# Transformer block on eight cores: VectorE's order in rounds 0 and 1, and the place of one gate product in round 7

## The chip, the cores and the metric

The kernel runs on the 8 NeuronCores of one Trainium2 chip, without exchange between them. The metric is the device time in microseconds of the slowest core, median of the runs. Engines are called by their names: TensorE (PE in the rows), VectorE (DVE), ScalarE (ACT), GpSimd (POOL) and the DMA queue on SyncE (SP).

## The reference

Each of 8 batch entries has 100 tokens of width 256 in `x` and 361 context tokens of width 192. Four steps follow one another:

```python
x = x + tanh(g_xattn[0]) * cross_attention(layernorm(x), ctx)      # 8 heads of 64
x = x + tanh(g_ffn[0])   * gated_cell(layernorm(x))                # recurrence over the batch
x = x + tanh(g_xattn[1]) * perceiver_attention(ctx, layernorm(x))  # 4 heads, masked
x = x + tanh(g_ffn[1])   * mixture_of_experts(layernorm(x))        # 32 experts, top 4
```

The second step is what ties the entries together. Its cell runs over the 8 batch entries, one after the other:

```python
def step(c, xt):
    ft = sigmoid(xt @ wf.T + c @ uf.T + bf)
    it = sigmoid(xt @ wi.T + c @ ui.T + bi)
    gt = tanh(xt @ wc.T + c @ uc.T + bc)
    return ft * c + it * gt
```

The output takes the last cell and each entry's own tokens. So every core computes steps 1 and 2 for all 8 entries, and steps 3 and 4 for its own.

## The kernel before, in words

**Rounds.** The loop over `p` has 32 pairs of heads; `b, c = divmod(p, 4)`, so a round `b` is one batch entry with 4 pairs, c = 0 to 3. Every engine walks the same loop in a program of its own, and they meet on semaphores alone. Matmuls work on each value split into a high and a low part (`kT0H`, `kT0L`, `WgH`, `WgL`, ...): ScalarE copies the high part, VectorE or GpSimd subtracts for the low part, and three products stand for one.

**One pair.** TensorE computes the scores of two heads (`score0`, L598). VectorE takes their row maxima (`maximum`, `nmax`, 100x361 read from PSUM), ScalarE the exponentials with their sums (`exps`, `P`, `esum`), TensorE transposes them (`turn`, L565), ScalarE copies head 2p out of PSUM and VectorE head 2p+1 (`turned`, `PT`).

**End of a round (c = 3).** `values0(b)` (L577) multiplies all 8 heads' `PT` with the values `v`. VectorE's `sums_inverted(b)` takes the reciprocal of the 8 sums and spreads it over 512 columns (`spare`), TensorE transposes that (`("ot", b)`, L604 out of `spare`), ScalarE copies it, VectorE multiplies it into the values (`normalise`, `oT`), ScalarE copies the high part `oTh`, VectorE subtracts for the low part `oTl` (`out_low`), and TensorE multiplies by `Wo0` (`("wo", b)`, at c = 1 of the next round).

**Beside it.** The function `around0(p, place)` lists the other products of a pair, in front of the scores and behind them. Named `("k", b, c)` and `("v", b, i)` they are keys and values of entry b, `("xt", b)` turns the normalised tokens of entries b and b+1 (`XN`, made by `standardise_next`), `("xc", b)` turns the tokens and cell for the gates, `("gfi", b)` and `("gc", b)` are the gate products with the weights `Wg`: f and i together (512 columns), then c (256 columns). After the loop, `AFTER0` lists what remains of entries 6 and 7. Each product takes the next PSUM bank of a ring of three (banks 1, 6, 0), or one that is given, and waits until the last user of that bank has been copied out.

**The gates' weights.** Four pieces of 768 columns. For pieces 0 and 1 GpSimd first subtracts a row (`over_last`, `Wg_raw`), which waits for the normalised tokens of entry 3 (`xn0`, 4); much later it takes their low parts too. For pieces 2 and 3 ScalarE makes the high part (`gates_high`, `WgH`) and VectorE the low part (`gates_low`, `WgL`). `low_ct` is VectorE's low part of the context (`cTL`).

**Order.** Nothing reorders these programs: each engine executes its instructions as written. In rounds 0 and 1 the statistics of entries 2 and 3 (`stats`, three short instructions each) stand at c = 1 and c = 3 of round 0, and GpSimd raises each variance to the power of -1/2 (`power0`, `RS`) before VectorE can normalise.

Of the kernel before, what the change touches and what calls it, by code (L numbers as in the profile page):

```python
# [7 lines left out]
NB = 8  # L8
S = 100
SP = 112  # L10
D = 256
KD = D // 128
# [30 lines left out]
class Jobs:  # L43
# [30 lines left out]
    def emptied(self, key):  # L74
        return self.count[key]
# [8 lines left out]
def build(nc, x, consts_in, ctx, ctx_t, mask, rows, w0, wo0, wgate, wout, wlat, wctx, wo1, wrt, wmoe, out):  # L84
# [7 lines left out]
    with ExitStack() as stack, ExitStack() as early, ExitStack() as late:  # L92
# [22 lines left out]
        X = Xrows[0:S, :, :]  # L115
# [157 lines left out]
        def around0(p, place):  # L273

            b, c = divmod(p, H0 // 2)
            n = b + 1
            if b == 0:
                first = [[("v", 0, 0)], [("q", 0, 1), ("k", 0, 3), ("v", 1, 0)], [("k", 1, 1)], [("v", 0, 2)]]
                second = [[("v", 0, 1), ("k", 0, 2)], [("k", 1, 0), ("v", 1, 1)], [], [("ot", 0), ("k", 1, 2), ("v", 1, 2)]]
            elif b == 1:  # L280
                first = [[("k", 1, 3)], [("xt", 2), ("v", 2, 0), ("wo", 0)], [("q", 2, 0)], [("v", 2, 1)]]
                second = [[], [("k", 2, 0), ("k", 2, 1)], [("xc", 0)], [("gfi", 0), ("ot", 1)]]
            elif b == NB - 1:
                first = [[], [("wo", b - 1)], [("kv", 0), ("kv", 1)], [("ot", b)]]
                second = [[("k", b, 2), ("k", b, 3)], [("gc", b - 2), ("v", b, 2)], [("xc", b - 1)], []]
            else:
                even = b % 2 == 0
                first = [[], [("q", b, 1) if even else ("xt", n), ("v", b, 2), ("wo", b - 1)], [("k", n, 0), ("k", n, 1)], [("v", n, 1)]]
                second = [[("k", b, 2), ("k", b, 3)], [("gc", b - 2), ("v", n, 0)], [("xc", b - 1)] if even else [("q", n, 0), ("xc", b - 1)],
                          [("gfi", b - 1), ("ot", b)]]  # L290
                if b == 5:
                    second[0].append(("ct", 0))
                    first[1].insert(0, ("ct", 1))
                    first[2].append(("ct", 2))
            return (second if place else first)[c]

        BEFORE0 = [("xt", 0), ("k", 0, 0), ("q0", 0, 0)]
        FIRST0 = [("q0", 0, 1), ("k", 0, 1)]
        AFTER0 = [("gfi", NB - 2), ("gc", NB - 2), ("wo", NB - 1), ("kv", 2)] + [(n, NB - 1) for n in ("cl", "x1", "gfi", "gc", "xo")]

        def left_by(key):
            if key[0] == "v":
                return "dve" if key[2] == LT - 1 else "act"
            if key[0] in ("wo", "ct"):
                return "dve"
            return "act" if key[0] in ("ot", "gfi", "gc", "kv", "xo") else "both"

        J1 = Jobs([bank[i] for i in (4, 5, 0, 7, 6)], [bank[1], bank[6], bank[0]], [bank[i] for i in (2, 0, 6, 3, 1, 2, 4, 5, 3)],
                  [(key, left_by(key)) for key in BEFORE0 + FIRST0 + [k for p in range(HEADS0 // 2) for i in range(2) for k in around0(p, i)] + AFTER0], {"xc": bank[7]})
        SBANK = [bank[2], bank[3], bank[4], bank[5]]  # L310

# [228 lines left out]
        def _(pe):  # L540
# [68 lines left out]
            def gates(key, pieces):  # L609
# [3 lines left out]
                    m = product(J1.bank(key)[0:S, 0:n], [t[:, j, :] for t in xc], [t[:, j, lo:lo + n] for t in Wg], j == pieces[0], j == pieces[-1])  # L613
                return m

            def half_gates(name, pieces, source, start):

                lo, n = GATES[name]
# [10 lines left out]
            def beside(key):  # L629
# [73 lines left out]
                elif name == "gfi":  # L703
                    if b == 0:
                        pe.wait_ge(wg_split, 2 * KD)
                    if b < NB - 1:
                        emptied(("xc", b))
                        m = gates(key, range(2 * KD))
                    else:
                        m = half_gates(name, range(KD), "x1", False)  # L710
                elif name == "gc":
                    m = gates(key, range(2 * KD)) if b < NB - 1 else half_gates(name, range(KD), "x1", False)
                elif name == "ct":
# [242 lines left out]
        def _(act):  # L956
# [31 lines left out]
            def turned(g):  # L988
                act.wait_ge(ptd, g + 1)
                if g >= H0:  # L990
                    act.wait_ge(pvd, g // H0)
                copy(PT0[:, g % H0, :], SBANK[g % QUAD][:, 0:LT * S]).then_inc(pt_a, 1)
# [80 lines left out]
            for p in range(HEADS0 // 2):  # L1073
                b, c = divmod(p, H0 // 2)
                turned(2 * p)
                if p and p % (H0 // 2) == 0:
                    out_high(p // (H0 // 2) - 1)
                for key in around0(p, 0):
# [16 lines left out]
                    exps(2 * p + 5)  # L1095
                for key in later:
                    beside(key)
                if b == NB - 1 and c == 3:
                    weights_high(1)
                if p in (3, 4):  # L1100
                    gates_high(p - 1)
                if p == 5:
# [78 lines left out]
        def _(dve):  # L1181
# [192 lines left out]
            for p in range(HEADS0 // 2):  # L1374
# [2 lines left out]
                turned(2 * p + 1)  # L1377
                if c == 0 and b:
                    normalise(b - 1)
                if c == 3:  # L1380
                    sums_inverted(b)
                for key in around0(p, 0):
                    if key == ("wo", NB - 3):
                        weights_low(0)
# [15 lines left out]
                if c % 2 and p + 1 < HEADS0 // 2:  # L1400
                    for i in range(QUAD):
                        maximum(2 * p + 2 + i)
                if p == 0:

                    dve.wait_ge(tanh_g, 1)
# [23 lines left out]
                if c == 0 and b == 4:  # L1429
# [1 line left out]
                    for i in range(LT):  # L1431
                        m = dve.tensor_scalar(ctok[:, i, :], ctok[:, i, :], mvc[:, i, 0:1], rstdc[:, i:i + 1], ALU.subtract, ALU.mult)
                    m.then_inc(cnd, 1)
                if b == 0 and c in (1, 3):
                    dve.wait_ge(ld_xrest, 16)
                    n = 2 if c == 1 else 3
                    stats(X[:, n, :], 0, n, st0)
                if c == 3 and b == 0:
                    standardise_next(2)
                if c == 3 and b == 1:  # L1440
                    put_bias(1)
                    put_bias(2)
                if c == 1 and b == 2:
                    put_bias(3)
                if c == 3 and b + 2 < NB:
                    low_ct(b + 2)
                if c == 3 and b == 0:
                    standardise_next(3)
                if p in (4, 5):
                    gates_low(p - 2, p - 3)  # L1450

            normalise_last(0)
            normalise_last(1)
            out_low_last(0)
            out_low_last(1)
            weights_low(1)
            for key in AFTER0:
                if key == ("wo", NB - 1):
                    new_cell(NB - 2)
# [205 lines left out]
```

## Time and profile before

| | |
|---|---|
| median of 3 runs | 277.44 us (277.28 to 277.51) |
| profiled execution | 277.77 us |
| its longest span, core 1 | 276.0 us (the eight: 273.7 to 276.0) |
| TensorE busy | 256.3 us, 93% |
| VectorE busy | 194.2 us, 70% |
| ScalarE busy | 142.8 us, 52% |
| GpSimd busy | 64.6 us, 23% |
| chain that ended last | TensorE 77%, VectorE 9%, ScalarE 5% |

The span reaches from the first to the last instruction of a core; the device time has 1.77 us around it. All rows below are of core 1 where no other is named, the core with the longest span.

### The profile page before, as it was taken

How to read it: one execution, taken by the hardware profiler on the slowest of the kernel's cores; microseconds unless marked ns; L12 is line 12 of the kernel's file. 1: busy time of each engine (PE TensorE's matmuls, PEld its weight loads, DVE VectorE, ACT ScalarE, POOL GpSimd, SP SyncE). 2: the span in 40 equal slices, each digit the busy share in tenths (PEclk: the TensorE clock that was granted, in tenths of full speed). 3: DMA queues.
4: the chain of work that ended last, by engine and by line, in shares of the span. 5: the costliest groups of instructions: out<-in, count | busy, mean ns of one | idle time of the engine just before them, and what ended most of it. 6: DMA issues, size and time to landing. Idle time of an engine off the chain costs nothing.

```text
span 276.0 us, 5155 instructions; the slowest of 8 cores (273.7 to 276.0 us)
## 1 busy us (share of the span) xinstructions
PE 256.3 (93%) x1902; PEld 205.4 (74%) x1902; DVE 194.2 (70%) x447; ACT 142.8 (52%) x351; POOL 64.6 (23%) x77
## 2 busy tenths in 40 slices
PE   5899994989999999999999999997888999999995
PEld 2468783869988988888797988877766656777774
DVE  2798867895995983995886595483687656957640
ACT  1385664664466475176275655473363426575620
POOL 1143715440610420340080050060180200000000
PEclk9999999999999999999999999997999999999999
DMA  5999982001001001000000000019160095482200
GB/s 74 280 256 358 296 302 86 0 2 54 2 2 54 2 2 54 4 0 2 0 0 4 1 2 2 0 59 341 59 228 2 1 313 221 152 305 78 76 0 15
DMA packets 6480, 25.46 MB, mean 92 GB/s; under 512 B 1096, under 2 KB 2008, under 8 KB 5176
## 3 DMA queue, kind: packets, MB, share of 16 engines
q1 hardware_dynamic: 6456, 25.14, 28.6%
q8 instruction: 15, 0.25, 0.3%
q14 instruction: 9, 0.07, 0.1%
HBM read 25.04 MB, written 0.10 MB: 91 GB/s over the span
## 4 chain that ended last, share of the span: by engine, by line
PE 77%; DVE 9%; ACT 5%; DMA 3%; issue 3%; POOL 1%; SPq 0%; DVEq 0%; ACTq 0%; POOLq 0%
PE bank L554 13%; PE bank L556 12%; PE bank L555 12%; PE bank L577 7%; PE bank L920 6%; PE bank L598 6%; PE bank L565 4%; DMA cT<-in_ctx_t 3%; PE bank L604 2%; PE bank L676 2%; PE bank L675 2%; PE bank L663 1%; PE bank L664 1%; DVE oTl L1327 1%; PE bank L911 1%
## 5 line engine op out<-in xcount | busy, mean ns | idle before, releaser
L985 ACT ACTIVATE P<-bank,nmax 100x361 f32<-100x361 f32 x64 | 35.3, 565 | 37.6 <-DVE nmax L1245 37.6
L410 POOL TENSOR_TENSOR RS<-MV,nhalf 100x1 f32<-100x1 f32 x18 | 11.1, 617 | 123.9 <-DVE MV L1199 69.9
L1245 DVE TENSOR_REDUCE nmax<-bank 100x1 f32<-100x361 f32 x64 | 29.7, 524 | 1.5 <-PE bank L598 1.5
L1251 DVE COPY PT<-bank 128x300 f32<-128x300 f32 x32 | 14.8, 463 | 18.8 <-PE bank L565 18.7
L1352 DVE TENSOR_TENSOR wL<-w_raw,wH 128x1024 fp32r<-128x1024 f32 x18 | 22.0, 1250 | 7.7 <-ACT wH L961 7.7
L565 PE MATMUL bank<-ident,P 100*128 100x100 f32 x192 | 22.0, 249 | 0.1
L1210 DVE TENSOR_TENSOR kT0L<-bank,kT0H 128x362 fp32r<-128x362 f32 x32 | 16.2, 530 | 7.4 <-ACT kT0H L961 7.1
L577 PE MATMUL bank<-PT,v 128*64 128x100 f32 (+1 forms) x384 | 19.9, 263 | 0.7 <-DVE v L1279 0.7
L565 PEld LDWEIGHTS bank<-ident,P 100*128 100x128 f32 x192 | 19.2, 140 | 1.7 <-ACT P L985 0.3
L577 PEld LDWEIGHTS bank<-PT,v 128*64 128x64 f32 (+1 forms) x384 | 18.2, 145 | 2.6 <-issue 1.5
L554 PE MATMUL bank<-WgH,xcH 128*100 128x512 f32 (+1 forms) x56 | 20.0, 357 | 0.0
L556 PE MATMUL bank<-WgH,xcL 128*100 128x512 f32 (+1 forms) x56 | 18.9, 338 | 0.0
L555 PE MATMUL bank<-WgL,xcH 128*100 128x512 f32 (+1 forms) x56 | 18.8, 336 | 0.0
L961 ACT ACTIVATE wH<-w_raw 128x1024 fp32r<-128x1024 f32 x18 | 18.5, 1058 | 0.0
L920 PE MATMUL bank<-w_raw,PTs 128*100 128x256 f32 x72 | 16.8, 379 | 0.0
L961 ACT ACTIVATE kT0H<-bank 128x362 fp32r<-128x362 f32 x32 | 14.2, 475 | 2.9 <-PE bank L664 2.8
L554 PE MATMUL bank<-wH,oTh 128*100 128x512 f32 x34 | 14.9, 438 | 0.0
L920 PEld LDWEIGHTS bank<-w_raw,PTs 128*100 128x100 f32 x72 | 11.8, 166 | 3.5
L961 ACT ACTIVATE PT<-bank 128x300 f32<-128x300 f32 x32 | 13.8, 432 | 0.2 <-PE bank L565 0.2
L556 PE MATMUL bank<-wH,oTl 128*100 128x512 f32 x34 | 13.4, 393 | 0.0
L555 PE MATMUL bank<-wL,oTh 128*100 128x512 f32 x34 | 13.3, 392 | 0.0
L985 ACT ACTIVATION_READ_ACCUMULATOR P<-bank,nmax 100x1 f32 x64 | 13.1, 205 | 0.0
(266 smaller groups left out, 690.6 us busy)
## 6 DMA issues: line engine op xcount, KB each, us to landing
w_raw<-in_wmoe SPq DMA_DIRECT2D x5, 1536.0 KB, 8.2
w_raw<-in_wmoe SPq DMA_DIRECT2D x4, 1024.0 KB, 9.3
cT<-in_ctx_t SPq DMA_DIRECT2D x8, 362.0 KB, 5.7
w_raw<-in_wmoe SPq DMA_DIRECT2D x4, 512.0 KB, 3.9
Wg_raw<-in_wgate SPq DMA_DIRECT2D x1, 1536.0 KB, 13.7
w_raw<-in_w SPq DMA_DIRECT2D x4, 256.0 KB, 8.1
Wlat<-in_wlat SPq DMA_DIRECT2D x1, 768.0 KB, 11.3
X<-in_x SPq DMA_DIRECT2D x1, 672.0 KB, 11.2
```

What stands on the lines that cost most here:

```text
L554: pe.matmul(dst, w[0], v[0], start=start, stop=False)
L555: pe.matmul(dst, w[0], v[1], start=False, stop=False)
L556: return pe.matmul(dst, w[1], v[0], start=False, stop=stop)
L565: m = pe.transpose(SBANK[g % QUAD][:, i * S:(i + 1) * S], P[:, g % QUAD, i * 128:(i + 1) * 128], ident[0:S, 0:S])
L577: m = pe.matmul(bank[7][e * DH:(e + 1) * DH, c * S:(c + 1) * S], v0[0:k, b % 2, i, h * DH:(h + 1) * DH], PT0[0:k, h, i * S:(i + 1) * S], s ...
L598: m = pe.matmul(SBANK[(2 * p + e) % QUAD][0:S, 0:LE], q[i][half], k[j][half], start=n == 0, stop=n == 2)
L920: m = pe.matmul(TOTAL[0:S, 0:D], PTs[:, g % 2, i * S:(i + 1) * S], w[:, i * D:(i + 1) * D], start=g == i == 0, stop=g == NGROUPS - 1 and i ...
L961: return act.activation(dst, src, ACT.Copy, scale=scale)
L985: act.activation(P[:, g % QUAD, 0:L], SBANK[g % QUAD][0:S, 0:L], ACT.Exp, bias=nmax[:, g:g + 1], accum_out=esum[:, g:g + 1]).then_inc(expd, 1)
L1210: return dve.tensor_tensor(dst, src, hi.bitcast(F), ALU.subtract)
L1245: dve.tensor_reduce(nmax[:, g:g + 1], SBANK[g % QUAD][0:S, 0:L], AX.X, ALU.max, negate=True).then_inc(maxed, 1)
L1352: dve.tensor_tensor(wL[n % HALVES][:, :, :], chunks(part(g, p), KD), wH[n % HALVES][:, :, :].bitcast(F), ALU.subtract).then_inc(w_low, 1)
```

## The change

The edits, place by place:

- VectorE, round 0: the statistics of entry 3 move from c = 3 to c = 1, beside those of entry 2. At c = 3 the two normalisations and `low_ct(2)` now stand in front of `("k", 1, 2)` and `("v", 1, 2)`.
- VectorE, c = 3 of all rounds: `sums_inverted(b)` moves from the front of the pair to behind the four maxima, and `low_ct(b + 2)` follows it at once.
- VectorE: the low parts of the gates' pieces 2 and 3 move from the ends of pairs 4 and 5 to the ends of pairs 3 and 4.
- Round 7, TensorE: `("gfi", 6)` moves from behind the values of round 7 to between the last transposes and `("ot", 7)`. It gets an order of its own (`gates_by_parts`): the eight products that need only the high part `xcH` first, then the four with `xcL`. It takes a bank of the ring; `("gc", 6)` takes bank 2, and bank 0 falls out of the list of the last banks. Also there, `weights_high(1)` (ScalarE) and `weights_low(1)` (VectorE), a piece of the experts' weights, move ahead.

```diff
-                first = [[], [("wo", b - 1)], [("kv", 0), ("kv", 1)], [("ot", b)]]
+                first = [[], [("wo", b - 1)], [("kv", 0), ("kv", 1)], [("gfi", b - 1), ("ot", b)]]
...
-        AFTER0 = [("gfi", NB - 2), ("gc", NB - 2), ("wo", NB - 1), ("kv", 2)] + [(n, NB - 1) for n in ("cl", "x1", "gfi", "gc", "xo")]
+        AFTER0 = [("gc", NB - 2), ("wo", NB - 1), ("kv", 2)] + [(n, NB - 1) for n in ("cl", "x1", "gfi", "gc", "xo")]
...
+            def gates_by_parts(key):
+
+                lo, n = GATES[key[0]]
+                dst = J1.bank(key)[0:S, 0:n]
+                pe.wait_ge(h1, J1.high[("xc", key[1])])
+                for j in range(2 * KD):
+                    pe.matmul(dst, xc[0][:, j, :], Wg[0][:, j, lo:lo + n], start=j == 0, stop=False)
+                    pe.matmul(dst, xc[0][:, j, :], Wg[1][:, j, lo:lo + n], start=False, stop=False)
+                emptied(("xc", key[1]))
+                for j in range(2 * KD):
+                    m = pe.matmul(dst, xc[1][:, j, :], Wg[0][:, j, lo:lo + n], start=False, stop=j == 2 * KD - 1)
                 return m
...
                 turned(2 * p)
+                if c == 3 and b == NB - 1:
+                    weights_high(1)
...
-                if b == NB - 1 and c == 3:
-                    weights_high(1)
...
-                if c == 3:
-                    sums_inverted(b)
...
                     for i in range(QUAD):
                         maximum(2 * p + 2 + i)
+                if c == 3:
+                    sums_inverted(b)
+                if c == 3 and b == 0:
+                    standardise_next(2)
+                    standardise_next(3)
+                if c == 3 and b + 2 < NB:
+                    low_ct(b + 2)
...
-                if b == 0 and c in (1, 3):
+                if b == 0 and c == 1:
                     dve.wait_ge(ld_xrest, 16)
-                    n = 2 if c == 1 else 3
-                    stats(X[:, n, :], 0, n, st0)
-                if c == 3 and b == 0:
-                    standardise_next(2)
+                    for n in (2, 3):
+                        stats(X[:, n, :], 0, n, st0)
...
-                if c == 3 and b + 2 < NB:
-                    low_ct(b + 2)
-                if c == 3 and b == 0:
-                    standardise_next(3)
-                if p in (4, 5):
-                    gates_low(p - 2, p - 3)
-
+                if p in (3, 4):
+                    gates_low(p - 1, p - 2)
+
+            weights_low(1)
             normalise_last(0)
             normalise_last(1)
             out_low_last(0)
             out_low_last(1)
-            weights_low(1)
```

VectorE in round 0, from the copies of pair 3 to the first low part of round 1, before the change (`v` 105x512 first is `("v", 0, 2)`, then `("v", 1, 2)`):

```order
L1251 COPY PT<-bank 128x300
L1256 RECIPROCAL esum<-esum 100x8
L1257 COPY spare<-esum 100x512
L1279 COPY v<-bank 105x512
L1245 TENSOR_REDUCE nmax<-bank 100x1 x4
L1210 TENSOR_TENSOR kT0L<-bank,kT0H 128x362
L1279 COPY v<-bank 105x512
L1196 BN_STATS bn<-X 100x6
L1197 BN_AGGR MV<-bn 100x2
L1203 TENSOR_SCALAR MV<-MV 100x1
L1206 TENSOR_SCALAR XN<-X,MV,RS 100x256
L1232 TENSOR_TENSOR cTL<-cT,cTH 128x724
```

And the same place now:

```order
L1264 COPY PT<-bank 128x300
L1292 COPY v<-bank 105x512
L1258 TENSOR_REDUCE nmax<-bank 100x1 x4
L1269 RECIPROCAL esum<-esum 100x8
L1270 COPY spare<-esum 100x512
L1219 TENSOR_SCALAR XN<-X,MV,RS 100x256 x2
L1245 TENSOR_TENSOR cTL<-cT,cTH 128x724
L1223 TENSOR_TENSOR kT0L<-bank,kT0H 128x362
L1292 COPY v<-bank 105x512
L1353 TENSOR_TENSOR WgL<-Wg_raw,WgH 128x768
L1264 COPY PT<-bank 128x300
```

The spread of the sums (`spare`) moved from in front of `v` and the maxima to behind them, both `XN` and `cTL` moved ahead of round 1's `kT0L` and `v`, and a `WgL` now stands behind that `v` where none stood.

TensorE at the end of round 7 before the change, from the last transposes on (`spare` is `("ot", 7)`, `PT,v` the values, `WgH,xcH` 100x512 the start of `("gfi", 6)`):

```order
L565 MATMUL bank<-ident,P 128x100 x6
L604 MATMUL bank<-ident,spare 128x100 x4
L577 MATMUL bank<-PT,v 64x100 x24
L554 MATMUL bank<-WgH,xcH 100x512
L555 MATMUL bank<-WgL,xcH 100x512
L556 MATMUL bank<-WgH,xcL 100x512
```

And now:

```order
L565 MATMUL bank<-ident,P 128x100 x6
L622 MATMUL bank<-WgH,xcH 100x512
L623 MATMUL bank<-WgL,xcH 100x512
L622 MATMUL bank<-WgH,xcH 100x512
L623 MATMUL bank<-WgL,xcH 100x512
L622 MATMUL bank<-WgH,xcH 100x512
L623 MATMUL bank<-WgL,xcH 100x512
L622 MATMUL bank<-WgH,xcH 100x512
L623 MATMUL bank<-WgL,xcH 100x512
L626 MATMUL bank<-WgH,xcL 100x512 x4
L604 MATMUL bank<-ident,spare 128x100 x4
L577 MATMUL bank<-PT,v 64x100 x24
```

The whole f and i product stands ahead of `("ot", 7)`, its four low products last; what is not shown behind the values is the c product and `("wo", 7)`, in the same order as before.

## Rows read from the trace of the kernel before

A row of a timeline has the start in us, the time taken in us, engine, line, operation, what it writes and reads, and in brackets the idle time of its engine just before it and what ended that. A row of a window has its bounds in us, its length, the busy time (and number of instructions) of PE, PEld, DVE, ACT and POOL, the granted TensorE clock as a share of 2.4 GHz, the share of the DMA engines and their GB/s.

**Rows 1.** Spans and mean granted TensorE clock of the cores.

```profile
core 7: 275.1 us, clock 0.994
```

**Rows 2.** Window of core 1 over rounds 2 to 6.

```profile
64.00:182.00 118.00, 117.21 (x1005) 101.46 (x1004) 89.65 (x215) 63.72 (x179) 27.54 (x38) 1.00 0.03 10
```

**Rows 3.** Timeline of TensorE in rounds 0 and 1: its three long waits.

```profile
34.08 2.30 PE L577 MATMUL bank<-PT,v 128*64 128x100 f32 x48 [0.67 <-DVE v L1279]
...
42.52 0.53 PE L639 MATMUL bank<-ident,XN 100*128 100x100 f32 x4 [1.74 <-DVE XN L1206]
...
46.69 0.33 PE L554 MATMUL bank<-Wo0H,oTh 128*100 128x256 f32 x1 [2.46 <-DVE oTl L1327]
```

**Rows 4.** Timeline of VectorE in rounds 0 and 1.

```profile
31.11 0.54 DVE L1210 TENSOR_TENSOR kT0L<-bank,kT0H 128x362 fp32r<-128x362 f32 x1 [0.75 <-ACT kT0H L961]
...
32.17 1.25 DVE L1257 COPY spare<-esum 100x512 f32<-100x512 f32 x1
33.34 0.68 DVE L1279 COPY v<-bank 105x512 f32<-105x512 f32 x1
33.95 1.84 DVE L1245 TENSOR_REDUCE nmax<-bank 100x1 f32<-100x361 f32 x4
...
38.93 0.69 DVE L1279 COPY v<-bank 105x512 f32<-105x512 f32 x1
...
41.96 0.41 DVE L1206 TENSOR_SCALAR XN<-X,MV,RS 100x256 f32<-100x256 f32 x1 [0.45 <-POOL RS L410]
42.28 0.46 DVE L1251 COPY PT<-bank 128x300 f32<-128x300 f32 x1
...
44.65 1.89 DVE L1327 TENSOR_TENSOR oTl<-oT,oTh 128x400 fp32r<-128x400 f32 x1
...
53.95 0.95 DVE L1340 TENSOR_TENSOR WgL<-Wg_raw,WgH 128x768 fp32r<-128x768 f32 x1
```

**Rows 5.** Timeline of GpSimd in rounds 0 and 1.

```profile
30.75 2.40 POOL L484 TENSOR_TENSOR Wo0L<-w_raw,Wo0H 128x1024 fp32r<-128x1024 f32 x1
...
42.51 3.60 POOL L467 TENSOR_TENSOR Wg_raw<-Wg_raw,w_raw 128x768 f32<-128x768 f32 x2 [0.59 <-DVE XN L1206]
...
54.28 4.10 POOL L511 TENSOR_TENSOR WgL<-Wg_raw,WgH 128x768 fp32r<-128x768 f32 x2 [1.19 <-ACT WgH L961]
```

**Rows 6.** Timeline of ScalarE at the end of round 0.

```profile
38.13 0.84 ACT L961 ACTIVATE WgH<-Wg_raw 128x768 fp32r<-128x768 f32 x1
```

**Rows 7.** Timeline of TensorE at the end of round 7.

```profile
187.69 0.53 PE L604 MATMUL bank<-ident,spare 100*128 100x100 f32 x4 [1.93 <-DVE spare L1257]
188.15 3.83 PE L577 MATMUL bank<-PT,v 128*64 128x100 f32 x48
191.91 0.54 PE L554 MATMUL bank<-WgH,xcH 128*100 128x512 f32 x1
...
194.83 0.28 PE L554 MATMUL bank<-WgH,xcH 128*100 128x256 f32 x1
```

**Rows 8.** Timeline of VectorE at the end of round 7.

```profile
186.02 0.57 DVE L1210 TENSOR_TENSOR xcL<-bank,xcH 128x400 fp32r<-128x400 f32 x1 [1.12 <-ACT xcH L961]
...
187.12 0.43 DVE L1257 COPY spare<-esum 100x512 f32<-100x512 f32 x1
...
192.90 0.65 DVE L1316 TENSOR_TENSOR oTl<-oT,oTh 128x200 fp32r<-128x200 f32 x2 [0.17 <-ACT oTh L961]
193.47 1.22 DVE L1352 TENSOR_TENSOR wL<-w_raw,wH 128x1024 fp32r<-128x1024 f32 x1
```

**Rows 9.** Timeline of TensorE: the values product of round 1.

```profile
57.91 2.29 PE L577 MATMUL bank<-PT,v 128*64 128x100 f32 x48
```

**Rows 10.** Window of core 1 in round 7.

```profile
190.00:192.00 2.00, 2.00 (x25) 1.76 (x22) 0.00 (x0) 0.00 (x0) 0.00 (x0) 0.50 1.04 320
```

**Rows 11.** Core 7: timeline of TensorE in round 0.

```profile
34.41 2.29 PE L577 MATMUL bank<-PT,v 128*64 128x100 f32 x48 [0.99 <-DVE v L1279]
```

**Rows 12.** Core 7: window in round 1.

```profile
48.00:50.00 2.00, 2.00 (x12) 1.69 (x12) 1.80 (x5) 0.00 (x0) 0.00 (x0) 0.50 0.00 0
```

More of the change, by code:

```diff
@@ L306, in left_by @@
             return "act" if key[0] in ("ot", "gfi", "gc", "kv", "xo") else "both"
-        J1 = Jobs([bank[i] for i in (4, 5, 0, 7, 6)], [bank[1], bank[6], bank[0]], [bank[i] for i in (2, 0, 6, 3, 1, 2, 4, 5, 3)],
+        J1 = Jobs([bank[i] for i in (4, 5, 0, 7, 6)], [bank[1], bank[6], bank[0]], [bank[i] for i in (2, 6, 3, 1, 2, 4, 5, 3)],
                   [(key, left_by(key)) for key in BEFORE0 + FIRST0 + [k for p in range(HEADS0 // 2) for i in range(2) for k in around0(p, i)] + AFTER0], {"xc": bank[7]})
@@ L614, in gates @@
                 return m
+            def gates_by_parts(key):
[8 more added lines that the diff above has]
+                    m = pe.matmul(dst, xc[1][:, j, :], Wg[0][:, j, lo:lo + n], start=False, stop=j == 2 * KD - 1)
+                return m
             def half_gates(name, pieces, source, start):
@@ L705, in beside @@
                         pe.wait_ge(wg_split, 2 * KD)
-                    if b < NB - 1:
+                    if b < NB - 2:
                         emptied(("xc", b))
@@ L709, in beside @@
                     else:
-                        m = half_gates(name, range(KD), "x1", False)
+                        m = gates_by_parts(key) if b == NB - 2 else half_gates(name, range(KD), "x1", False)
                 elif name == "gc":
```

## The prediction

> **What bounds the kernel now.** The spans come first, since the metric is the slowest core. That is core 1 with 276.0 us; core 7 follows with 275.1 [rows 1]. The window over rounds 2 to 6 comes next: TensorE is busy for 117.21 of 118.00 us at full clock [rows 2]. There only less work for TensorE would help, and the change removes none, so its reordering in those rounds can only cost. What can be gained lies where TensorE stands still: in rounds 0 and 1, and at the end of round 7.
>
> The timeline of TensorE in rounds 0 and 1 shows three waits [rows 3]: 0.67 us in front of the values of round 0, on VectorE's copy of `v`; 1.74 us in front of the transposes of `XN`, on the normalisation of entry 3; 2.46 us in front of `("wo", 0)`, on `oTl`. Together 4.87 us, all released by VectorE. In round 7 it waits 1.93 us on VectorE's `spare` in front of `("ot", 7)`, and then does the values in 3.83 us [rows 7], where those of round 1 took 2.29 [rows 9]. The window inside says why: the granted clock is 0.50, so 1.2 GHz [rows 10]. On this core the clock fell behind that idle stretch.
>
> The profiled execution took 277.77 us, 1.77 more than the span of core 1, and 0.33 more than the median of 277.44. I make the sum against 277.77 and take the 0.33 off at the end.
>
> **First wait, 0.67 us.** VectorE copied `v` at 33.34 since `spare` stood ahead: that took 1.25 us from 32.17 on [rows 4], where the same copy took 0.43 in round 7 [rows 8], and it ended at 33.42, just behind GpSimd's `Wo0L`, which ran until 30.75 + 2.40 = 33.15 [rows 5]. Now `v` goes first, at about 32.2, and is done by 32.9. TensorE is ready for the values at 34.08 - 0.67 = 33.41. Gain 0.67. The added statistics at c = 1 cost nothing: VectorE idled 0.75 us there in front of `kT0L`, on ScalarE [rows 4]. Without this cover they would cost at most their own time, which is below one `XN` and one `PT` together, 0.9 us.
>
> **Second wait, 1.74 us.** Behind `v` come the maxima (1.84 us [rows 4]), to 34.8. The reciprocal and an undisturbed `spare` (0.43 and about 0.2) end at 35.4. The transposes of `spare` are wanted behind the values, at 33.41 + 2.2 = 35.6 (a values product at full clock, worked out below): 0.2 us of slack. Then two `XN` of 0.41 [rows 4], to about 36.2. TensorE wants them at 42.52 - 1.74 - 0.67 = 40.1. Gain 1.74, with 3.9 us to spare.
>
> **Third wait, 2.46 us.** TensorE would now be ready for `("wo", 0)` at 46.69 - 4.87 = 41.8. When is `oTl` there? This is the place where the change turns against itself. `XN` of entry 3 releases GpSimd's two `over_last` (3.60 us for both [rows 5]), 6 us earlier than before, and a `WgL` of 0.95 us [rows 4] now stands in VectorE's queue ahead of the copy of `PT`, of `oT` and of `oTl`. Both work out of SBUF only. What that does the old trace shows once: `oTl` started at 44.65 while GpSimd ran from 42.51 to 46.11, and took 1.89 us, to 46.54, that is 0.43 behind GpSimd's end [rows 4, 5]; in round 7 two halves of it took 0.65 together [rows 8]. So I count such a VectorE operation as held until the GpSimd instruction is over.
>
> GpSimd could begin at 36.2, but `cTL` follows `XN` at once (about 0.9, as `WgL`) and has gone first. In the old trace GpSimd's pair at 54.28, begun under a running `WgL` that ended at 54.90, took 4.10 us instead of 3.60 [rows 4, 5]. So the two run from about 37.0 to 38.8 and from there to 40.6. VectorE comes to the new `WgL` when the second `v` is copied: 38.93 - 0.67 + 0.69 = 38.95 [rows 4]. Its high part is there, at 38.13 + 0.84 - 0.67 = 38.3 [rows 6]. The second `over_last` has then just begun, and `WgL` ends about 0.8 behind it, at 41.4. From the start of `PT` to the start of `oTl` it was 44.65 - 42.28 = 2.37 us [rows 4]; `oTl` undisturbed takes 0.6; TensorE started 0.15 behind its end. That gives 41.4 + 2.37 + 0.6 + 0.15 = 44.5, against 46.69. Of 4.87 us some 2.6 are waited again, and 2.2 are gained in these two rounds.
>
> The Trainium skill speaks against this edit in SBUF — State Buffer, section Who interferes with whom: a VectorE instruction with two SBUF inputs contends with a GpSimd instruction that reads SBUF, and whichever was issued first blocks the other for its whole length. By that rule `WgL` waits for the second `over_last`, as I have counted; without it `WgL` would end at 39.9 and the gain be 3.7 us. The stretched `oTl` of 1.89 us agrees with it.
>
> Behind that the old order returns: the second `WgL` (0.95) stands where the first stood, and the one at 53.95 is gone from a place where ScalarE is waited for. So nothing is added or gained there. In rounds 1 to 6 the spread of the sums is wanted behind the values (2.2 us) and the f and i product (2.9 us, from 191.91 to 194.83 [rows 7]), so 5.1 us behind the scores. VectorE then has at most two maxima, 0.9 us, and 0.65 us for the sums in front. Cost nothing, slack 3.5 us.
>
> **Round 7.** TensorE's last transposes end at 187.69 - 1.93 = 185.76. `xcH` is there when VectorE starts on it, at 186.02 [rows 8]; `xcL` ends at 186.59, long before the eight high products are through. The banks that the product and `("ot", 7)` take were emptied in earlier pairs, and `("gc", 6)` waits for none. So the product runs from 186.05 on, for 2.92 us [rows 7], and fills 1.64 of the 1.93 us. It ends at 188.97, and `spare` is there at 187.55 [rows 8]. The transposes take 0.46 as before, from 187.69 to 188.15. With 0.3 us of idleness I expect the clock to stay at 2.4 GHz, so that the values take what they did in round 1: 3.83 - 2.29 = 1.54 us less, and 2.22 us until the next product starts, not the 3.76 from 188.15 to 191.91. Together 3.18: the c product would start at 188.97 + 0.46 + 2.22 = 191.65 and not 194.83.
>
> Behind it `("wo", 7)` is new in its closeness to the values: only the c product (half the columns, 1.46 us) covers VectorE and ScalarE, which ended `oTl` at 193.55, 1.64 behind the values' end at 191.91. Its first half is enough to start, and that is 0.3 earlier: 1.3. I cost this at 0 and at most 0.2. `wL` (1.22 us [rows 8]) now lies between 187.55 and the values' end, where VectorE has nothing else, and no more in front of the new cell. DMA issues hang on the products' count and only come earlier.
>
> **Sum.** 2.2 + 3.2 = 5.4 us: 277.77 - 5.4 = 272.4, less 0.33: **272.0**. Core 1 then ends at 270.6. Core 7 had waited 0.99 us for `v`, not 0.67 [rows 11], and lost its clock in round 1, 0.50 in the window from 48 to 50 us [rows 12], where core 1 kept it. If that stays away (0.5 to 1.0 us), it ends at 275.1 - 2.5 - 0.5 to 1.0 - 1.64 = 270.0 to 270.5, beside core 1.
>
> **Rivals.** Times are against 277.44.
> - *VectorE slips between the two `over_last`.* The two come within 0.2 us of each other (38.8 and 38.95). Then `WgL` ends at 39.9, the gain is 3.7 + 3.2: 270.5. For it: a small error in my starts. Chance 0.17.
> - *The clock falls all the same*, in the 2.6 us still idle at 42 to 44, or in round 7. Core 7 fell behind the same waits [rows 12]; core 1 did not, with 1.74 and 2.46 us. One fall costs 1.54: 273.5. Chance 0.20.
> - *Rounds 0 and 1 give nothing*: what is early is waited for again further on, since `oTl` and then `PT`, `XN`'s low part and the maxima all hang on VectorE. Only 3.2 is left: 274.2. Against it: VectorE's own queue gets shorter by the contention that is gone. Chance 0.09.
> - *Slower.* The spread of the sums comes too late for `("ot", b)`. It costs from 3.5 us of lateness on in six rounds, and must reach 3.5 + 5.9 / 6 = 4.5 us to make the kernel slower, 278.0 or more. Only a GpSimd instruction in front of `spare` could hold it, of 1.8 to 2.4 us, and none of these lies there in each round. Chance 0.03.
> - *No change within 0.2%* (0.55 us, about what a measurement can tell): 0.01.
>
> The forecast has 0.50, from 271.3 to 272.6. For 8 in 10 the range goes from the first rival, 270.2, to the third, 274.3. Faster 0.96, same 0.01, slower 0.03.
>
> **What would show it.** Right: the wait on `v` and that on `XN` are gone from TensorE's timeline; in front of `("wo", 0)` 2 to 3 us remain, released by `oTl`; the new `WgL` takes over 2 us; `over_last` starts at 36 to 37; TensorE's idle time in front of the f and i product of round 7 is 0.3 us, and the values there take 2.3 us at clock 1.0. Wrong: a `WgL` of 0.95 in round 0, a clock of 0.50 anywhere in 42 to 50 or 186 to 192, a wait in front of `("ot", 0)` or `("wo", 7)`.

## The result, and the profile after

The changed kernel takes 271.09 us (270.62 to 287.86, 4 runs) against 277.36 (277.24 to 277.51, 4 runs) before; the ratio is 0.9768 with a 95% interval of 0.9749 to 0.9787. The run of 287.86, in which two cores had a mean granted clock of 0.89, is left out of the ratio, as such runs are from the times further down, and without it the median is 270.87. The forecast was 272.0, its range 270.2 to 274.3. The profiled execution took 271.31 us, and its longest span is that of core 0, 269.4 us, where core 1 had 276.0 before; the eight lie between 267.6 and 269.4. All rows of after are of core 0. From the page: the span, the busy times, and the granted clock in 40 slices.

```profile
span 269.4 us, 5156 instructions; the slowest of 8 cores (267.6 to 269.4 us)
PE 255.3 (95%) x1902; PEld 204.2 (76%) x1902; DVE 191.1 (71%) x447; ACT 142.5 (53%) x351; POOL 64.7 (24%) x77
PEclk9999999999999999999999999999999999999999
```

TensorE's timeline in rounds 0 and 1, against [rows 3]:

```profile
34.01 2.30 PE L577 MATMUL bank<-PT,v 128*64 128x100 f32 x48
36.23 0.56 PE L604 MATMUL bank<-ident,spare 100*128 100x100 f32 x4
...
40.53 0.51 PE L652 MATMUL bank<-ident,XN 100*128 100x100 f32 x4
...
43.40 0.34 PE L554 MATMUL bank<-Wo0H,oTh 128*100 128x256 f32 x1 [1.17 <-DVE oTl L1340]
...
53.01 0.41 PE L598 MATMUL bank<-kT0H,qT0H 64*100 64x362 f32 x2 [0.71 <-DVE qT0L L1301]
...
53.96 0.41 PE L598 MATMUL bank<-kT0H,qT0H 64*100 64x362 f32 x2 [0.21 <-DVE PT L1264]
```

The wait on `v` and that on `XN` are gone, on all eight cores. In front of `("wo", 0)` 1.17 us are left of 2.46, not the 2.6 of the forecast. From the values of round 0 to `("wo", 0)` it was 46.69 - 34.08 = 12.61 us [rows 3], and is now 43.40 - 34.01 = 9.39. With the 0.67 in front of the values that makes 3.9 us gained on core 1's timeline, where the forecast had 2.2. VectorE on the same stretch, against [rows 4]:

```profile
32.95 0.69 DVE L1292 COPY v<-bank 105x512 f32<-105x512 f32 x1 [0.26 <-PE bank L689]
33.62 1.85 DVE L1258 TENSOR_REDUCE nmax<-bank 100x1 f32<-100x361 f32 x4
...
35.62 0.43 DVE L1270 COPY spare<-esum 100x512 f32<-100x512 f32 x1
35.96 0.73 DVE L1219 TENSOR_SCALAR XN<-X,MV,RS 100x256 f32<-100x256 f32 x2
36.61 0.91 DVE L1245 TENSOR_TENSOR cTL<-cT,cTH 128x724 fp32r<-128x724 f32 x1
...
38.85 0.69 DVE L1292 COPY v<-bank 105x512 f32<-105x512 f32 x1
39.46 0.95 DVE L1353 TENSOR_TENSOR WgL<-Wg_raw,WgH 128x768 fp32r<-128x768 f32 x1
40.33 0.46 DVE L1264 COPY PT<-bank 128x300 f32<-128x300 f32 x1
...
42.68 0.56 DVE L1340 TENSOR_TENSOR oTl<-oT,oTh 128x400 fp32r<-128x400 f32 x1
```

`v` goes first, `spare` takes 0.43 us and not 1.25, `XN` is ready at 36.7. The decisive row is `WgL`: 0.95 us, not over 2. It was GpSimd that lost time, in its two subtractions for `Wg_raw`. The first row is the pair in the timeline, the second the same two in the view of the tile (number, then shortest, median and longest duration in ns, then first and last start in us):

```profile
36.84 5.26 POOL L467 TENSOR_TENSOR Wg_raw<-Wg_raw,w_raw 128x768 f32<-128x768 f32 x2 [1.85 <-DVE XN L1219]
```

```profile
L467 POOL TENSOR_TENSOR Wg_raw<-Wg_raw,w_raw x2: 2388/2650/2913, 36.8 to 39.2; 128x768 f32<-128x768 f32 x1, 127x768 f32<-127x768 f32 x1
```

Each of the two took 1.8 us before [rows 5]. The second starts at 36.84 + 2.39 = 39.23, and `WgL` 0.2 us behind it, at 39.46. Now the first is longer by 0.6 us, where `cTL` ran beside it, the second by 1.1, where `WgL` did. No engine waits for GpSimd here, so its loss costs nothing. Round 7, TensorE, against [rows 7]:

```profile
182.83 0.45 PE L622 MATMUL bank<-WgH,xcH 128*100 128x512 f32 x1 [0.38 <-ACT xcH L974]
...
184.74 1.08 PE L626 MATMUL bank<-WgH,xcL 128*100 128x512 f32 x4
185.66 0.51 PE L604 MATMUL bank<-ident,spare 100*128 100x100 f32 x4
186.09 2.29 PE L577 MATMUL bank<-PT,v 128*64 128x100 f32 x48
188.32 0.36 PE L554 MATMUL bank<-WgH,xcH 128*100 128x256 f32 x1
...
189.83 0.33 PE L554 MATMUL bank<-Wo0H,oTh 128*100 128x256 f32 x1
```

The transposes ended at 182.83 - 0.38 = 182.45, so to the c product it is 5.87 us; before it was 194.83 - 185.76 = 9.07. That is 3.20 gained, 3.18 forecast. The values took 2.29 us, not 3.83, and `("wo", 7)` starts without a wait. VectorE in round 7, against [rows 8]:

```profile
182.72 0.57 DVE L1223 TENSOR_TENSOR xcL<-bank,xcH 128x400 fp32r<-128x400 f32 x1 [1.11 <-ACT xcH L974]
...
183.82 0.43 DVE L1270 COPY spare<-esum 100x512 f32<-100x512 f32 x1
184.16 1.22 DVE L1365 TENSOR_TENSOR wL<-w_raw,wH 128x1024 fp32r<-128x1024 f32 x1
188.51 0.64 DVE L1323 TENSOR_TENSOR oT<-bank,spare 128x200 f32<-128x200 f32 x2 [3.13 <-PE bank L577]
```

`wL` has its 1.22 us inside a stretch that ends in 3.13 us of idleness. The account: 46.69 - 43.40 = 3.29 us from rounds 0 and 1 and 3.20 from round 7 are 6.5, and the longest span fell by 6.6. The 3.29 is below 3.9 because the slowest core is another one, whose first data came 0.6 us later (values at 34.01, where core 1 had been ready at 33.41).

### The profile page after: what moved, and what is told of

The parts are those of the page before. It is cut to its first block, busy times and chain, and to the rows that moved or that the text cites. A ratio compares the mean times of both kernels' runs of the same rounds, so it can differ in the third digit from the quotient of the medians.

```text
span 269.4 us, 5156 instructions; the slowest of 8 cores (267.6 to 269.4 us)
## 1 busy us (share of the span) xinstructions
PE 255.3 (95%) x1902; PEld 204.2 (76%) x1902; DVE 191.1 (71%) x447; ACT 142.5 (53%) x351; POOL 64.7 (24%) x77
## 4 chain that ended last, share of the span: by engine, by line
PE 77%; DVE 6%; ACT 6%; DMA 4%; SPq 3%; issue 3%; POOL 0%; DVEq 0%; ACTq 0%
PE bank L554 13%; PE bank L556 11%; PE bank L555 11%; PE bank L577 7%; PE bank L598 6%; PE bank L933 6%; PE bank L565 4%; DMA cell<-in_rows 4%; PE bank L604 2%; PE bank L689 2%; PE bank L688 2%; PE bank L676 1%; PE bank L677 1%; PE bank L924 1%; ACT P L998 1%
## 5 line engine op out<-in xcount | busy, mean ns | idle before, releaser
L410 POOL TENSOR_TENSOR RS<-MV,nhalf 100x1 f32<-100x1 f32 x18 | 10.0, 558 | 118.4 <-DVE MV L1212 70.6
L554 PE MATMUL bank<-WgH,xcH 128*100 128x256 f32 (+1 forms) x52 | 18.4, 353 | 0.0
L577 PE MATMUL bank<-PT,v 128*64 128x100 f32 (+1 forms) x384 | 18.4, 251 | 0.0
L577 PEld LDWEIGHTS bank<-PT,v 128*64 128x64 f32 (+1 forms) x384 | 16.8, 136 | 1.9 <-issue 1.7
L556 PE MATMUL bank<-WgH,xcL 128*100 128x256 f32 (+1 forms) x52 | 17.3, 333 | 0.0
L555 PE MATMUL bank<-WgL,xcH 128*100 128x256 f32 (+1 forms) x52 | 17.2, 332 | 0.0
L1042 ACT ACTIVATE gate_fi<-bank 100x512 f32<-100x512 f32 x8 | 4.8, 598 | 18.0 <-PE bank L556 15.2
```

The lines of the kernel that those rows point to most:

```text
L554: pe.matmul(dst, w[0], v[0], start=start, stop=False)
L555: pe.matmul(dst, w[0], v[1], start=False, stop=False)
L556: return pe.matmul(dst, w[1], v[0], start=False, stop=stop)
L577: m = pe.matmul(bank[7][e * DH:(e + 1) * DH, c * S:(c + 1) * S], v0[0:k, b % 2, i, h * DH:(h + 1) * DH], PT0[0:k, h, i * S:(i + 1) * S], s ...
```

## The experiments

Two theories stood. **A, the port:** VectorE and GpSimd get in each other's way when both read from SBUF, as the prediction counted, and what is left of the third wait is decided by which of the two comes first, VectorE's `WgL` or the second of GpSimd's subtractions. **B, the queue:** 1.17 us is simply the length of VectorE's work, and GpSimd has no part in it. For the clock: it fell behind idleness, or for another reason. Ratios are to the kernel before on the same chip.

**One half at a time.** `r7_only` is the kernel before with the part of round 7 alone; `r01_only` is the changed kernel with round 7 as before.

```diff
 # r7_only, against before
-                first = [[], [("wo", b - 1)], [("kv", 0), ("kv", 1)], [("ot", b)]]
+                first = [[], [("wo", b - 1)], [("kv", 0), ("kv", 1)], [("gfi", b - 1), ("ot", b)]]
...
+                        m = gates_by_parts(key) if b == NB - 2 else half_gates(name, range(KD), "x1", False)
```

> The kernel before with the part of round 7 alone. My account (the stretch is refilled and the clock stays up): from TensorE's last transposes to the c product 5.9 us instead of 9.07 on core 1, so 3.2 us less on a core whose clock fell there, 1.6 on one whose clock did not: 274.2 to 275.2 us, ratio 0.988 to 0.992. Rival (the two parts need each other, since the clock in round 7 depends on what rounds 0 and 1 leave): the values still take 3.8 us at 1.2 GHz, 275.8 us.

> The changed kernel with round 7 as it was before. My account: the waits on v and XN gone, 1.17 us left in front of the product with Wo0, 3.9 us less in rounds 0 and 1; 273.4 us where the slowest core's clock still falls in round 7, 272.0 where it doesn't; ratio 0.981 to 0.986. Rival (rounds 0 and 1 give back part of it later on): under 3 us less, 274.5 us or more.

`r7_only`: 275.34 us (274.52 to 276.19), ratio 0.9907 (0.9874 to 0.9941). `r01_only`: 273.59 (272.31 to 274.24), ratio 0.9838 (0.9802 to 0.9874). Before took 277.98 on that chip. So the halves give 2.6 and 4.4 us, together 7.0, where the changed kernel's ratios of 0.9768 above and of 0.9749 and 0.9766 below make 6.4 to 7.0 of 277.98: they add up. The larger one is that which I had put at 2.2. That it is also more than the 3.9 counted on core 1 fits the clock: in rounds 0 and 1 seven cores of before lose it, and none of `r01_only`. In `r7_only` round 7 is repaired on all cores, but the clock falls early on seven of eight. Its slowest core, 1, in rounds 0 and 1, the timeline and then the stretch from 46 to 48 us (length, busy time of PE, PEld, DVE, ACT and POOL, granted clock, DMA share, GB/s):

```profile
42.59 0.53 PE L652 MATMUL bank<-ident,XN 100*128 100x100 f32 x4 [1.74 <-DVE XN L1219]
46.76 0.51 PE L554 MATMUL bank<-Wo0H,oTh 128*100 128x256 f32 x1 [2.26 <-DVE oTl L1340]
```

```profile
46.00:48.00 2.00, 1.24 (x6) 1.27 (x7) 1.97 (x4) 0.15 (x1) 0.18 (x1) 0.50 0.00 0
```

In `r01_only` all eight cores wait 1.93 or 1.94 us in front of `("ot", 7)`; seven then do the values in 2.29 us. Core 3, the slowest with 271.9 us against 270.3 for the next, does not:

```profile
183.64 0.53 PE L604 MATMUL bank<-ident,spare 100*128 100x100 f32 x4 [1.94 <-DVE spare L1257]
184.11 3.82 PE L577 MATMUL bank<-PT,v 128*64 128x100 f32 x48
```

```profile
186.00:188.00 2.00, 2.00 (x25) 1.76 (x22) 0.00 (x0) 0.00 (x0) 0.00 (x0) 0.50 0.99 276
```

In one of the four runs of `r01_only` no core lost the clock (all eight means are 1.000). It took 272.31 us, the three others 273.50 to 274.24. One core in eight sets the time of a kernel that is measured by its slowest core.

**The idle time filled with nothing useful.** `before_filled` is the kernel before, with seven products whose result nobody reads in front of `("ot", 7)`.

```diff
+                if p == HEADS0 // 2 - 1:
+                    pt_wait(HEADS0 - 4)
+                    for i in range(7):
+                        pe.matmul(bank[2][0:S, :], W0H[:, 0, 0, 0:S], W0H[:, 0, 0, :], start=True, stop=True)
```

> The kernel before with seven products of 512 columns, whose result nobody reads, put into TensorE's idle 1.93 us of round 7, in front of the turned sums; nothing else changes. If the values' 3.83 us come from the clock that fell behind this idleness, they take 2.3 us at a granted clock of 1.0 on every core, and the cores that lost 1.54 us end that much earlier: 275.8 to 276.3 us. If the clock falls for another reason (or the idleness in rounds 0 and 1 counts), the values still take 3.8 us on a core or two and the time stays at 277.4 us.

It took 276.30 and 276.06 us, as expected, but two times are too few for a ratio with an interval. Core 1, round 7:

```profile
185.14 1.85 PE L750 MATMUL bank<-W0H 128*100 128x512 f32 x7
187.30 0.53 PE L604 MATMUL bank<-ident,spare 100*128 100x100 f32 x4 [0.32 <-DVE spare L1261]
187.76 2.29 PE L577 MATMUL bank<-PT,v 128*64 128x100 f32 x48
```

The values take 2.29 us on all eight cores. That alone is thin, since in before only two of eight cores took longer. The mean clocks of the other runs say more. Core 0 of before, which lost the clock both in rounds 0 and 1 and in round 7, has a mean of 0.981. On this chip 11 of the 56 means of before (seven runs of eight cores) are 0.981, none of the 16 of `before_filled` is below 0.988, and none of the 32 of `r7_only` is below 0.987. So useless work in the same place very probably keeps the clock, as the f and i product does. Of the 3.20 us of round 7 on core 1, 3.83 - 2.29 = 1.54 are then the clock's, and 1.66 come from work put where TensorE stood still.

**The low parts back where they stood.** `gates_late`, and once more beside the changed kernel on a third chip, `gates_late_again`:

```diff
-                if p in (3, 4):
-                    gates_low(p - 1, p - 2)
+                if p in (4, 5):
+                    gates_low(p - 2, p - 3)
```

> The changed kernel with VectorE's low parts of the gates' pieces back at the ends of pairs 4 and 5. My account: the one at the end of pair 3 is the last thing that holds oTl, so PT, oT and oTl come 0.9 us earlier and of the 1.17 us in front of the product with Wo0 some 0.3 remain; GpSimd's two subtractions are no longer stretched by it and end before oTl starts: 0.8 us less than the changed kernel, 270.2 us. Rival (the waits move: oTl then runs into GpSimd's second subtraction, as it did before the change, for 1.9 us instead of 0.6): 0.5 us slower than the changed kernel.

> The changed kernel with the first two low parts of the gates' weights left where they stood before (pairs 4 and 5), a second time, beside the changed kernel on the same chip. If the low part at pair 3 is what costs the rest of the third wait, the wait in front of wo of round 0 is 0.3 us on every core again, and the time is 0.8 to 1.0 us below that of the changed kernel beside it (some 269.9 us). If the first comparison was one of two chips, the two times agree within 0.3 us.

`gates_late`: 269.89 us (269.80 to 270.37), ratio 0.9714 (0.9689 to 0.9739). `gates_late_again`: 269.9, ratio 0.9738 (0.9716 to 0.9760). The changed kernel beside it (`after_third`) took 270.79, ratio 0.9766 (0.9748 to 0.9785), and 270.79 once more in another comparison (`after_again`, ratio 0.9749, 0.9732 to 0.9766). The low part moved to pair 3 costs 0.9 us even where it takes only its own 0.95, since it stands ahead of `oTl`. Core 0 of `gates_late`:

```profile
42.56 0.33 PE L554 MATMUL bank<-Wo0H,oTh 128*100 128x256 f32 x1 [0.30 <-DVE oTl L1340]
```

It is 0.30 or 0.31 us on all eight cores of both runs, from 1.17. This version beats both kernels. Of the 1.17 us, 0.87 are therefore VectorE's queue, as B says. What GpSimd can add to it the next one asks.

> The changed kernel once more, as the yardstick for the kernels beside it: 270.6 to 271.4 us; 1.17 us in front of the product with Wo0, and WgL at 0.95 us on every core.

> The changed kernel itself, for the comparison on one chip: 270.8 us, with 1.17 us of waiting in front of wo of round 0.

**VectorE a little later.** `nudge` is the changed kernel with one more instruction, 0.42 us long, whose result nobody reads, in front of the first `WgL`.

```diff
+                if p == 3:
+                    own_result(dve.bn_stats(bn[:, :], X[:, 3, :]))
                 if p in (3, 4):
                     gates_low(p - 1, p - 2)
```

> The changed kernel with one more statistics instruction (0.42 us, result unused) on VectorE in front of the first WgL, so that WgL comes some 0.45 us later, when GpSimd's second subtraction has surely begun. If a VectorE instruction out of SBUF waits for a GpSimd instruction that holds the port (the theory of the prediction, with a race that WgL won in the changed kernel), WgL starts at about 39.9 us on core 0's timeline and ends 0.8 us behind the end of the second subtraction, taking 1.6 to 2.0 us, the second subtraction takes 1.8 instead of 2.9, and the product with Wo0 comes 1.3 to 1.6 us later than in the changed kernel: ratio to before 0.982, about 272.3 us. Rival (the two engines just don't hinder each other at this place): WgL takes 0.95 and the product comes 0.45 later, 271.5 us.

273.04 us (272.94 to 273.08), ratio 0.9831 (0.9811 to 0.9851): 0.42 us more work cost 2.2 us against the 270.79 of the changed kernel beside it. Core 0: VectorE, GpSimd, TensorE.

```profile
37.99 0.69 DVE L1292 COPY v<-bank 105x512 f32<-105x512 f32 x1
39.05 1.92 DVE L1353 TENSOR_TENSOR WgL<-Wg_raw,WgH 128x768 fp32r<-128x768 f32 x1
```

```profile
35.97 4.18 POOL L467 TENSOR_TENSOR Wg_raw<-Wg_raw,w_raw 128x768 f32<-128x768 f32 x2 [1.81 <-DVE XN L1219]
```

```profile
43.95 0.33 PE L554 MATMUL bank<-Wo0H,oTh 128*100 128x256 f32 x1 [2.59 <-DVE oTl L1340]
```

Now GpSimd's second subtraction, begun at 38.3, is not stretched by `WgL`, and `WgL` takes 1.92 us: it ends 0.82 behind GpSimd's end at 40.15, nearly its whole length, as if it had begun only then. The wait of 2.59 us is the forecast's 2.6, but in another kernel than the one it was made for. Theory B alone would give 1.17 + 0.43 = 1.60. The Trainium skill says so in SBUF — State Buffer, section Who interferes with whom: a VectorE instruction with two SBUF inputs and a GpSimd instruction that reads SBUF contend, and the one issued first blocks the other to its end. This run agrees with it, `WgL` taking 1.92 us behind GpSimd's start. In the changed kernel the recorded starts do not: there `WgL` came 0.2 us behind GpSimd's and was not held. Either the recorded start is not the moment that decides, or the rule does not hold so close to it; no row tells which. The remaining 0.8 us of the 2.2 I put to the clock: it fell on cores 3, 5 and 6 behind that wait. Core 3, the slowest, took 238.9 us from its first copy of `v` (32.37) to its end, core 0, which kept the clock, 237.8 (from 32.08).

**The sums back in front.** `sums_front` has `sums_inverted` at the head of each c = 3, in all rounds.

```diff
+                if c == 3:
+                    sums_inverted(b)
                 for key in around0(p, 0):
...
-                if c == 3:
-                    sums_inverted(b)
```

> The changed kernel with the spread of the sums back in front of v and the maxima in every round. My account: the waits on XN do not come back (3.9 us of slack), the wait on v comes back on the cores whose GpSimd is late with Wo0L (0.4 to 0.9 us) and on no other, and spare takes 1.3 us there: 271.1 to 271.9 us. Rival (the sums' place is worth nothing, or the maxima gain from it in every round): no wait on v on any core and 271.0, or over 272.5.

273.26 us (272.62 to 274.04), ratio 0.9841 (0.9813 to 0.9870): the expectation missed. I had expected a returned wait on `v`, and in no core's timeline is there one in round 0. What came was the port again. Core 0:

```profile
38.95 1.94 DVE L1353 TENSOR_TENSOR WgL<-Wg_raw,WgH 128x768 fp32r<-128x768 f32 x1
```

```profile
35.90 4.18 POOL L467 TENSOR_TENSOR Wg_raw<-Wg_raw,w_raw 128x768 f32<-128x768 f32 x2 [2.59 <-DVE XN L1219]
```

```profile
43.88 0.33 PE L554 MATMUL bank<-Wo0H,oTh 128*100 128x256 f32 x1 [2.16 <-DVE oTl L1340]
```

With the sums in front the maxima start later, ScalarE's exponentials behind them too, and `kT0L` waits 1.11 us for ScalarE, where it was 0.68. So from GpSimd's first start to `WgL` it is 3.05 us, where the changed kernel has 2.62, and `WgL` comes 0.7 us behind the second subtraction's start at 38.3. The wait is 2.16 to 2.28 us on all cores, and the clock fell on three. So the sums' new place earned something that is not in its own wait: it brings `WgL` early enough not to be held by GpSimd.

**The context's low part behind `v`.** `ct_behind_v` moves the `cTL` at the end of round 0 behind the second copy of `v`, so that GpSimd's first subtraction runs beside nothing.

```diff
-                if c == 3 and b + 2 < NB:
+                if c == 3 and b + 2 < NB and b:
                     low_ct(b + 2)
...
+                if p == 3:
+                    low_ct(2)
```

> The changed kernel with the low part of cT at the end of round 0 moved behind the second copy of v. GpSimd's first subtraction then runs beside nothing of VectorE that reads two SBUF tensors: the pair starts at 36.3 and takes 3.6 us, not 5.26, ending near 39.9. cTL comes to VectorE at 39.5, while the second subtraction runs, is held until 39.9 by the port and ends near 40.8; WgL follows to 41.7, PT and oT to 42.8, kT0L without a wait, oTl to 43.9. By this the wait in front of wo of round 0 grows from 1.17 to 1.8 us, and the time by 0.6 us. If instead the stretch of the pair has nothing to do with cTL, it still takes 5.26 us and its end lies at 41.6, and cTL and WgL are held until there, the wait grows to over 3 us.

273.82 us (273.75 to 274.22), ratio 0.9880 (0.9860 to 0.9900). GpSimd did as theory A says, the time did not: 3.0 us above the changed kernel beside it, not 0.6. Core 0:

```profile
38.33 1.79 DVE L1245 TENSOR_TENSOR cTL<-cT,cTH 128x724 fp32r<-128x724 f32 x1
40.04 0.95 DVE L1353 TENSOR_TENSOR WgL<-Wg_raw,WgH 128x768 fp32r<-128x768 f32 x1
```

```profile
35.71 3.64 POOL L467 TENSOR_TENSOR Wg_raw<-Wg_raw,w_raw 128x768 f32<-128x768 f32 x2 [4.74 <-DVE XN L1219]
```

```profile
40.26 0.47 PE L554 MATMUL bank<-W0H,cTH 128*128 128x512 f32 x1 [0.35 <-DVE cTL L1245]
43.97 0.33 PE L554 MATMUL bank<-Wo0H,oTh 128*100 128x256 f32 x1 [2.31 <-DVE oTl L1340]
```

The pair took 3.64 us, not 5.26, and now `cTL` was held, 1.79 us for 0.91. It came to VectorE at 2.62 us behind GpSimd's first start, as `WgL` does in the changed kernel; but there the first subtraction had been stretched by `cTL`, which put the second one's start off to 2.4, and here it starts at 1.8. So `cTL` in its place is what lets `WgL` through. That is inferred: in this run it was `cTL` that came at that moment, and no run has `WgL` there behind an unstretched first subtraction. Two waits make 2.66 us, 1.5 more than 1.17, and the clock fell behind them on five cores, of which core 3 came second with 271.7. Core 4, the slowest with 272.1, had lost it before all this, from 13 to 16 us, behind 2.31 us of idleness in front of its first product with `W0`, and was 2.1 us behind core 0 at the copy of `v` (33.91 against 31.82), so its last place does not come from the edit. The kernel's four runs, with other cores slowest, agree within 0.2%.

**The product whole.** `whole_product` makes the f and i product of round 7 wait for both halves of `xc`.

```diff
-                pe.wait_ge(h1, J1.high[("xc", key[1])])
+                emptied(("xc", key[1]))
...
-                emptied(("xc", key[1]))
```

> The changed kernel, but its f and i product of round 7 waits for both halves of xc before its first multiplication, in place of doing the eight products with the high half first. The low half ends some 0.6 us behind the high one (182.72 + 0.57 against 182.83 on core 0 of the changed kernel). If the early start is what the split earns, TensorE stands still for about 0.9 us and not 0.38, and the time is 0.5 us above that of the changed kernel. The clock should stay at 1.0, since 0.9 us is well below the 1.93 us behind which it fell; if idleness of this length is enough for it to fall on some core, the time is 1.5 to 2 us above. A rival: the product's order in parts earns nothing, because something else comes last behind it; then the times agree.

271.25 us (271.20 to 271.61; 270.79 beside it), ratio 0.9788 (0.9765 to 0.9811). Core 1:

```profile
182.70 0.45 PE L622 MATMUL bank<-WgH,xcH 128*100 128x512 f32 x1 [0.98 <-DVE xcL L1222]
```

The wait is 0.98 or 0.99 us on all eight cores, 0.60 more than 0.38, and the clock stays at 1.0 behind it. The time is 0.5 us longer by the medians, 0.6 by the ratios (0.9788 against 0.9766), whose intervals overlap. So the rows show the 0.6 us of idleness, and the time agrees with its being paid for at its length.

**ScalarE's high part later.** `gates_late_high_late` also moves the second high part of `WgH`, on ScalarE, from the end of pair 5 into pair 6.

> The kernel with the gates' low parts late, and ScalarE's high part of piece 1 (0.85 us) moved from the end of pair 5 to behind the copies of pair 6's first list, so that qT0H comes 0.85 us earlier. The waits of 0.73 and 0.21 us on qT0L and PT in round 1 shrink to 0.2 or nothing, and GpSimd's second low part of the gates ends about 1 us later, at about 56.0 us on a core whose gate product starts at 56.5: 269.2 us. Rival (the gate product then waits for GpSimd): 269.9 us or more, with a wait in front of gfi.

269.76 us (269.60 to 270.95), ratio 0.9721 (0.9699 to 0.9743): the same as `gates_late`, and not the 269.2 expected. The wait of 0.73 us on `qT0L` became 0.24 and that of 0.21 on `PT` became 0.60, so all but 0.1 us of it only changed its name.

**The clock, over all of these.** For each stretch of idleness of TensorE in the profiled executions, on how many cores the granted clock went from 1.0 (2.4 GHz) to 0.50 (1.2 GHz) behind it:

| idle in front of | us | kernels | cores that fell |
|---|---|---|---|
| `XN` and then `oTl`, round 0 (fell behind the first or the second) | 1.74, then up to 2.47 | before, `r7_only`, `before_filled` | 21 of 24 |
| `oTl`, round 0 | 2.59 | `nudge` | 3 of 8 |
| `cTL`, then `oTl` | 0.35, then 2.31 | `ct_behind_v` | 5 of 8 |
| `oTl`, round 0 | 2.16 to 2.28 | `sums_front` | 3 of 8 |
| `spare`, round 7 | 1.93 | before, `r01_only` | 3 of 16 |
| `oTl`, round 0 | 1.17 | after three times, `r01_only`, `whole_product` | 0 of 40 |

## Why the prediction came out as it did

- **First and second wait: right.** 0.67 and 1.74 us are gone. `spare` was ready 0.2 us before its transposes, as counted, and `XN` was ready at 36.69, 3.8 us before its transposes at 40.53, where 3.9 were counted.
- **Third wait: the term was mis-sized.** The step that failed is "the second `over_last` has then just begun, and `WgL` ends about 0.8 behind it, at 41.4". The two starts were foreseen to 0.1 us: 0.15 apart in the forecast, some 0.2 on the chip. What I took for granted is that the recorded start decides who is first. Of the signs that were to show it right two stayed away (2 to 3 us left in front of `("wo", 0)`, a `WgL` of over 2 us), and one that was to show it wrong came (a `WgL` of 0.95 in round 0). At 0.2 us behind it `WgL` was not held, and GpSimd was stretched instead; at 0.3 behind (`oTl` in the kernel before), 0.7 (`nudge`, `sums_front`) and 0.8 (`ct_behind_v`) VectorE was held. So 1.17 us were waited again, not 2.6. It is the first rival, with its 3.7 us in these rounds (measured 3.9), to which I gave 0.17. With starts 0.15 us apart it should have had nearly even odds, though its condition, that `WgL` comes ahead of the second `over_last`, is not what the starts show.
- **The time in the range for part of the reason.** That it lies in the range with the third wait mis-sized by 1.5 us is owed to the range, which reached down to that rival. The repeats with 270.79 and the 270.87 of the first comparison lie nearer to the rival's 270.5 than to 272.0. The profiled execution, 271.31, has 0.6 us of later data on its slowest core.
- **Round 7: right, and in its parts.** 3.20 against 3.18; idle 0.38 against 0.3, values 2.29 as forecast, `("wo", 7)` at no cost, where I had allowed 0.2.
- **The clock: right for the changed kernel, incomplete for the old one.** It stays at full speed on all cores. But I read two cores of before only. Seven of eight lost it in rounds 0 and 1; core 1, by whose rows I made the sum, is the one that did not, and core 0 lost it twice. This fits the 2.6 us of `r7_only`, between 3.20 and 1.66: a core that had kept the clock in round 7 has only the 1.66 to gain there, and the slowest core of `r7_only` is one that lost it in rounds 0 and 1.
- **The sums: at no cost**, as said, and the third rival, that early work is waited for again further on, did not happen: the later waits of 0.71 and 0.21 us are those which core 1 had before.
- **Missed altogether:** that `WgL` at pair 3 costs 0.9 us by its length alone even when it is not held. The forecast's rival had it inside its 3.7, but I never weighed leaving the edit out; that version is the fastest here.

## What to carry to other kernels

When a VectorE instruction with two inputs in SBUF and one of GpSimd are due within a few tenths of a microsecond of each other, do not decide who wins: price both outcomes, and give them nearly even chances. Better, move work that nobody waits for from in front of the chain that TensorE waits for. And read the granted clock of every core before the sum is made on one: where the slowest core is the metric, an idle stretch that costs the clock on one core in eight costs the kernel.

## What was not expected of the hardware

- A `WgL` of 0.95 us beside GpSimd stretched GpSimd's instruction from 1.8 to 2.9 us, by more than its own length; behind GpSimd it took 1.92 itself. Either way one of the two pays about a microsecond, and only one of them was waited for.
- The same idle stretch of 1.93 us in round 7 cost the clock on 3 of 16 cores, each running the same program as its seven neighbours. What decides between the cores stays open: no experiment here tells it.
- On core 0 of before the fall came at the first wait and made the second shorter, 1.60 us in place of 2.46, since TensorE at half speed came later to it. A slow clock hides idle time, and a shorter wait is not always a better one. Core 0 of before:

```profile
44.74 0.50 PE L554 MATMUL bank<-Wo0H,oTh 128*100 128x256 f32 x1 [1.60 <-DVE oTl L1327]
```

```profile
42.00:44.00 2.00, 1.14 (x3) 0.33 (x1) 1.75 (x2) 2.00 (x5) 2.00 (x2) 0.50 0.00 1
```
